# A state-space block and a routed expert layer on one core: y_cross and y_back by pairs, fewer small VectorE operations, new orders in the pair loop

### What is the reference?

```python
dA = dt * A;  dAcs = cumsum(dA, chunk)
scores  = einsum('bcihn,bcjhn->bcijh', Cc, Bc) * exp(dAcs_i - dAcs_j) * causal * dt
y_intra = einsum('bcijh,bcjhp->bcihp', scores, xc)
h[c+1]  = chunk_decay[c] * h[c] + chunk_state[c]          # scan over chunks
y_cross = einsum('bcthn,bchnp,bcth->bcthp', Cc, h_states, exp(dAcs))
y = y_intra + y_cross + xp * D_param
y = y / rms(y) * norm_w * silu(z)
x = layernorm(x + y @ W_out.T)

logits = -sum((x[:, :, None] - keys)**2, -1) + x @ rw.T + rb
topv, topi = top_k(logits, 4);  w = softmax(topv)
out = layernorm(x + sum_k w[k] * (gelu(x @ w1[e_k].T + b1[e_k]) @ w2[e_k].T + b2[e_k]))
```

### What does the change do?

`y_cross` and `y_back` take both tiles of a pair in one call, with the products of tile 2m (rows 0 to 63 of the output) and tile 2m + 1 (rows 64 to 127) alternating, and stand behind both `y_intra` of the pair. The running count of chosen experts is no longer kept in bf16 by two VectorE additions (`count_chosen`) and added in by matmuls; TensorE makes the pair's own counts and one VectorE addition (`next_base`) keeps the running slot base in f32. `slots` reduces straight to integers. The sum of the gates comes from ScalarE's accumulator, in one activation for each tile. The squared inverse deviation is one more ScalarE operation in place of a VectorE one. The positions product and the orders on TensorE, VectorE and ScalarE are new; `gates` of pair s - 3 stands behind `causal0` of tile 2s - 1 and not near the step's end, and `y_scale` and `y_add` stand ahead of `causal0` of tile 2s. Removed lines begin with -, added ones with +.

```diff
@@ -585,19 +585,19 @@
                            xz[t % 4][:, g * Q:(g + 1) * Q], start=True, stop=True, skip_group_check=True)
                 m.then_inc(s1["st_mm"], 1)
 
-            def y_cross(t):
-                m_, s = t // 2, t % 2
-                if t == 0:
-                    pe.wait_ge(kb_done, 1)
+            def y_cross(m_):
+                if m_ == 0:
                     pe.wait_ge(fE_act, 1)
                     pe.wait_ge(fC_act, 1)
-                pe.wait_ge(s1["h_dve"], t * NC + 1)
-                pe.wait_ge(s1["cb_act"], t + 1)
+                pe.wait_ge(s1["h_dve"], (2 * m_ + 1) * NC + 1)
+                pe.wait_ge(s1["cb_act"], 2 * m_ + 2)
                 after(s1["y_dve"], m_)
                 for j in range(2):
                     for q in range(NC):
-                        m = mm(bank[5][s * Q:(s + 1) * Q, q * D + j * 64:q * D + (j + 1) * 64], cb[t % 4][:, j, q * Q:(q + 1) * Q],
-                               hs[t % 4][:, q, j, :], start=(j == 0 and q == 0), stop=False, skip_group_check=True)
+                        for s in range(2):
+                            m = mm(bank[5][s * Q:(s + 1) * Q, q * D + j * 64:q * D + (j + 1) * 64],
+                                   cb[(2 * m_ + s) % 4][:, j, q * Q:(q + 1) * Q], hs[(2 * m_ + s) % 4][:, q, j, :],
+                                   start=(j == 0 and q == 0), stop=False, skip_group_check=True)
                 m.then_inc(s1["yc_mm"], 1)
 
...
@@ -613,14 +613,14 @@
                                sc[t % 4][:, a % 2 * 8 + a // 2 * 2 + c_ // 2 * 4 + c_ % 2, :], start=True, stop=True, skip_group_check=True)
                 m.then_inc(s1["yi_mm"], 1)
 
-            def y_back(t):
-                s = t % 2
-                y = bank[5][s * Q:(s + 1) * Q, 0:NC * D].rearrange("p (q a c w) -> p q a c w", q=NC, a=4, c=4)
+            def y_back(m_):
                 pick = ident.rearrange("p (c z q w) -> p q c z w", c=4, z=2, q=NC)[:, :, :, 0, :]
-                pe.wait_ge(s1["yit_act"], t + 1)
+                pe.wait_ge(s1["yit_act"], 2 * m_ + 2)
                 for a in range(4):
-                    m = mm(y[:, :, a, :, :], yiT[t % 2][:, a * Q:(a + 1) * Q], pick, start=False, stop=(a == 3),
-                           skip_group_check=True)
+                    for s in range(2):
+                        y = bank[5][s * Q:(s + 1) * Q, 0:NC * D].rearrange("p (q a c w) -> p q a c w", q=NC, a=4, c=4)
+                        m = mm(y[:, :, a, :, :], yiT[s][:, a * Q:(a + 1) * Q], pick, start=False, stop=(a == 3),
+                               skip_group_check=True)
                 m.then_inc(s1["y_mm"], 1)
 
...
@@ -657,13 +654,11 @@
                 if m_ == 0:
                     pe.wait_ge(bf_done, 1)
                 pe.wait_ge(s1["msk_dve"], m_ + 1)
-                after(s1["acc_dve"], m_)
                 for q in range(NC):
-                    at_q = late[:, 288 + q * E:288 + (q + 1) * E]
-                    mm(at_q, before[:, :], msk[m_ % 2][:, q, :], start=True, stop=False)
-                    if q == 1:
-                        mm(at_q, ones16[:, :], msk[m_ % 2][:, 0, :], start=False, stop=False)
-                    m = mm(at_q, ones16[:, :], acc[m_ % 2][:, :], start=False, stop=True)
+                    mm(late[:, 288 + q * E:288 + (q + 1) * E], before[:, :], msk[m_ % 2][:, q, :], start=True, stop=(q == 0))
+                mm(late[:, 288 + E:288 + 2 * E], ones16[:, :], msk[m_ % 2][:, 0, :], start=False, stop=True)
+                for q in range(NC):
+                    m = mm(late[:, 320:320 + E], ones16[:, :], msk[m_ % 2][:, q, :], start=(q == 0), stop=(q == 1))
                 m.then_inc(s1["pos_mm"], 1)
...
@@ -709,24 +699,21 @@
 
             for s in range(1, NP):
                 tile(project_cb, 2 * s, first=4)
+                pair(positions, s - 3)
                 tile(scores, 2 * s - 1)
-                pair(skip_products, s - 1)
-                tile(y_cross, 2 * s - 2)
-                tile(y_cross, 2 * s - 1)
-                pair(positions, s - 3)
+                tile(project, 2 * s, first=2)
                 pair(y_transpose, s - 2)
-                tile(project, 2 * s, first=2)
+                tile(project_cb, 2 * s + 1, first=3)
                 pair(out_product, s - 2)
                 tile(y_intra, 2 * s - 2)
                 tile(states, 2 * s, first=2)
-                tile(project_cb, 2 * s + 1, first=3)
+                tile(project, 2 * s + 1, first=3)
+                pair(skip_products, s - 1)
                 tile(scores, 2 * s, first=2)
-                tile(project, 2 * s + 1, first=3)
-                tile(y_back, 2 * s - 2)
                 tile(y_intra, 2 * s - 1)
+                pair(y_cross, s - 1)
+                pair(y_back, s - 1)
                 tile(states, 2 * s + 1, first=3)
-                tile(y_back, 2 * s - 1)
-
 
             def rows_transpose(b):
...
@@ -784,16 +771,14 @@
 
             scores(15)
             skip_products(7)
-            y_cross(14)
-            y_cross(15)
+            y_cross(7)
             positions(5)
             y_intra(14)
             y_transpose(6)
             early_blocks()
             out_product(6)
             y_intra(15)
-            y_back(14)
-            y_back(15)
+            y_back(7)
...
             def square_sums(m_):
                 root_of_var(m_)
-                stt(out=xq[m_ % 2][:], in0=mv[m_ % 2][:, :, 1], scalar=float(D), in1=rv[m_ % 2][:], op0=ALU.mult,
+                if m_ == NP - 1:
+                    tt(rw[m_ % 2][:], rv[m_ % 2][:], rv[m_ % 2][:], ALU.mult).then_inc(rw_dve, 1)
+                    ve.wait_ge(rw_dve, 1)
+                stt(out=xq[m_ % 2][:], in0=mv[m_ % 2][:, :, 1], scalar=-float(D), in1=rw[m_ % 2][:], op0=ALU.mult,
                     op1=ALU.mult).then_inc(s1["xq_dve"], 1)
-                ve.wait_ge(s1["xq_dve"], 2 * m_ + 1)
-                tt(xq[m_ % 2][:], xq[m_ % 2][:], rv[m_ % 2][:], ALU.mult).then_inc(s1["xq_dve"], 1)
...
-            def count_chosen(m_):
-                ve.wait_ge(s1["msk_dve"], m_ + 1)
-                after(s1["pos_mm"], m_)
-                after(s1["acc_dve"], m_)
-                tt(acc1[:], acc[m_ % 2][:], msk[m_ % 2][:, 0, :], ALU.add).then_inc(s1["acc1_dve"], 1)
-                ve.wait_ge(s1["acc1_dve"], m_ + 1)
-                tt(acc[(m_ + 1) % 2][:], acc1[:], msk[m_ % 2][:, 1, :], ALU.add).then_inc(s1["acc_dve"], 1)
+            def next_base(m_):
+                now = c("ebase") if m_ == 0 else base[m_ % 2][:]
+                tt(base[(m_ + 1) % 2][:], late[:, 320:320 + E], now, ALU.add).then_inc(s1["base_dve"], 1)
 
             def place(m_):
                 ve.wait_ge(s1["pos_mm"], m_ + 1)
+                after(s1["base_dve"], m_)
+                now = c("ebase") if m_ == 0 else base[m_ % 2][:]
                 tt(pos[m_ % 2][:], late[:, 288:288 + NC * E].rearrange("p (q e) -> p q e", q=NC),
-                   c("ebase").unsqueeze(1).broadcast_to([P, NC, E]), ALU.add).then_inc(s1["pl_dve"], 1)
+                   now.unsqueeze(1).broadcast_to([P, NC, E]), ALU.add).then_inc(s1["pl_dve"], 1)
+                next_base(m_)
 
             def slots(m_):
                 ve.wait_ge(s1["pl_dve"], m_ + 1)
                 tt(ohs[m_ % 2][:], oh[m_ % 2][:], pos[m_ % 2][:].unsqueeze(2).broadcast_to([P, NC, TOPK, E]),
                    ALU.mult).then_inc(s1["ohs_dve"], 1)
-                ve.wait_ge(s1["ohs_dve"], 2 * m_ + 1)
-                ve.tensor_reduce(slf[m_ % 2][:], ohs[m_ % 2][:], AX_X, ALU.add).then_inc(s1["ohs_dve"], 1)
-                ve.wait_ge(s1["ohs_dve"], 2 * m_ + 2)
-                ve.tensor_copy(sli[:, 2 * m_:2 * m_ + 2, :], slf[m_ % 2][:]).then_inc(s1["sli_dve"], 1)
+                ve.wait_ge(s1["ohs_dve"], m_ + 1)
+                with nc.allow_low_precision("whole numbers below 2 ** 24"):
+                    ve.tensor_reduce(sli[:, 2 * m_:2 * m_ + 2, :], ohs[m_ % 2][:], AX_X, ALU.add).then_inc(s1["sli_dve"], 1)
 
             def gates(m_):
...
                 if m_ == NP - 1:
                     ve.wait_ge(ge_pool, 1)
+                    ve.tensor_reduce(gsum[m_ % 2][:], ge[m_ % 2][:], AX_X, ALU.add).then_inc(gsum_dve, 1)
+                    ve.wait_ge(gsum_dve, 1)
                 else:
                     ve.wait_ge(s1["ge_act"], m_ + 1)
-                ve.tensor_reduce(gsum[m_ % 2][:], ge[m_ % 2][:], AX_X, ALU.add).then_inc(s1["gsum_dve"], 1)
-                ve.wait_ge(s1["gsum_dve"], 2 * m_ + 1)
-                ve.reciprocal(gr[m_ % 2][:], gsum[m_ % 2][:]).then_inc(s1["gsum_dve"], 1)
-                ve.wait_ge(s1["gsum_dve"], 2 * m_ + 2)
+                ve.reciprocal(gr[m_ % 2][:], gsum[m_ % 2][:]).then_inc(s1["gr_dve"], 1)
+                ve.wait_ge(s1["gr_dve"], m_ + 1)
                 tt(rows_all[:, 2 * m_:2 * m_ + 2, RG:ROW], ge[m_ % 2][:], gr[m_ % 2][:].unsqueeze(2).broadcast_to([P, NC, TOPK]),
...
 
             for s in range(1, NP):
-                if s > 1:
-                    sum0(2 * s - 1)
```

(91 more changed lines are left out.)

9 lines of the change are left out of this document (1 added, 8 removed).

### What did one profiled run look like?

How to read it: one execution, slowest core, us unless ns; L and a number is a source line. 1 busy time by engine, 2 the same in 40 slices (tenths; PEclk the granted TensorE clock), 3 DMA queues, 4 the chain that set the end, 5 groups by cost and what they waited for, 6 DMA issues and landing times.

```text
span 336.3 us, 11210 instructions
## 1 busy us (share of the span) xinstructions
PE 283.8 (84%) x3256; PEld 256.6 (76%) x3257; DVE 207.9 (62%) x926; ACT 205.4 (61%) x721; POOL 143.8 (43%) x146
## 2 busy tenths in 40 slices
PE   3988888778687877929879899999999999997792
PEld 3977777566575765718878889999999999996571
DVE  3137567785868678656578766656565566672072
ACT  1563255562645535317767677888888888987165
POOL 2000000026355362777766777555465556343200
PEclk9976799997989789578999999999999999999899
DMA  7999800001010111133222223222222222200494
GB/s 222 278 348 396 377 7 4 2 11 62 23 51 34 38 44 29 51 86 84 77 78 65 83 77 98 71 76 69 76 63 76 68 65 69 53 26 11 151 376 97
DMA packets 25406, 33.40 MB, mean 99 GB/s; under 512 B 4315, under 2 KB 18164, under 8 KB 24976
## 3 DMA queue, kind: packets, MB, share of 16 engines
q1 hardware_dynamic: 20576, 23.36, 22.7%
q0 software_dynamic: 4352, 8.79, 7.7%
q10 hardware_dynamic: 432, 0.67, 0.8%
HBM read 21.82 MB, written 11.50 MB: 99 GB/s over the span
## 4 chain that ended last, share of the span: by engine, by line
PE 46%; DMA 5%; issue 4%; POOL 3%; DVE 2%; ACT 1%; SPq 1%; POOLq 0%; ACTq 0%; DVEq 0%
PE bank L751 16%; PE bank L773 16%; PE bank L746 4%; PE bank L735 2%; PE bank L763 2%; POOL xrows L1917 2%; DMA yrows<-shared,idi 2%; DMA w1s<-yrows 2%; PE bank L835 2%; DMA shared<-xrows 1%; PE bank L838 1%; DMA xrows<-rows_all,sli 1%; DVE shared L971 1%; PE bank L653 0%; POOL yrows L1938 0%
## 5 line engine op out<-in xcount | busy, mean ns | idle before, releaser
L1917 POOL DMA_INDIRECT xrows<-rows_all,sli x64 | 63.0, 985 | 105.6 <-issue 81.2
L1938 POOL DMA_INDIRECT yrows<-shared,idi x72 | 75.8, 1053 | 57.1 <-ACT shared L1843 32.0
L1822 ACT ACTIVATE shared<-bank,shared 128x128 f32<-128x128 f32 x256 | 72.9, 368 | 19.3 <-PE bank L751 19.3
L751 PE MATMUL bank<-shared 128*128 128x128 f32 x512 | 69.5, 279 | 5.5 <-issue 5.5
L751 PEld LDWEIGHTS bank<-shared 128*128 128x128 f32 x512 | 63.4, 195 | 7.5 <-issue 7.1
L773 PE MATMUL bank<-w2s,shared 128*128 x512 | 67.9, 276 | 0.7 <-DVE shared L1489 0.4
L773 PEld LDWEIGHTS bank<-w2s,shared 128*128 128x128 f32 x512 | 62.3, 192 | 1.1 <-issue 1.1
L1475 DVE COPY shared<-w1s 128x644 f32 x64 | 32.8, 512 | 28.4 <-issue 27.0
L1843 ACT ACTIVATE shared<-shared,idg 128x128 f32<-128x128 f32 x72 | 29.9, 417 | 9.2 <-DVE shared L1489 7.8
L735 PE MATMUL bank<-cst,shared 128*128 128x128 f32 x72 | 20.5, 285 | 6.7 <-DMA shared<-xrows 6.7
L1807 ACT ACTIVATE shared<-bank 128x128 f32<-128x128 f32 x72 | 20.6, 286 | 7.9 <-PE bank L735 7.9
(11 more groups left out here) (231 smaller groups left out, 499.1 us busy)
## 6 DMA issues: line engine op xcount, KB each, us to landing
shared<-xrows SPq DMA_DIRECT2D x64, 70.0 KB
w1s<-in_w1T SPq DMA_DIRECT2D x1, 4128.0 KB, 24.8
w2s<-in_w2T SPq DMA_DIRECT2D x1, 4096.0 KB, 22.9
w1s<-yrows SPq DMA_DIRECT2D x8, 512.0 KB, 7.4
yrows<-shared,idi POOLq DMA_INDIRECT x72
xrows<-zrow SPq DMA_DIRECT2D x1, 1120.0 KB, 13.9
xp_all<-in_xp SPq DMA_DIRECT2D x1, 1024.0 KB, 7.2
w1s<-in_b SPq DMA_DIRECT2D x1, 1024.0 KB, 21.8
```

The source lines that it names most:

```text
L751: m = mm(hidden_bank(u)[:, f * P:(f + 1) * P], w[:, f * P:(f + 1) * P], xbT[u][:, :], start=True, stop=True)
L1822: m = act(hT[u][:, f * P:(f + 1) * P], hidden_bank(u)[:, f * P:(f + 1) * P], ACT.Gelu, bias=w[:, F + f:F + f + 1])
L1917: po.indirect_dma_start(out=xrows, out_offset=bass.IndirectOffsetOnAxis(ap=sli[:, g, k:k + 1], axis=0), in_=rows_all[:, g, :], in_offset=N ...
L1938: po.indirect_dma_start(out=yrows, out_offset=bass.IndirectOffsetOnAxis(ap=idi[r][:, 0:1], axis=0), in_=yw[r][:, :], in_offset=None, bound ...
```

### What were the times without the change?

| | before |
|---|---|
| time, median of 3 | 340.12 us (336.31 to 340.53) |
| the profiled execution's own time | 338.18 us |
| its span | 336.3 us |
| TensorE busy, matmuls | 283.8 us (84%) |
| VectorE busy | 207.9 us (62%) |
| ScalarE busy | 205.4 us (61%) |
| GpSimd busy | 143.8 us (43%) |
| granted TensorE clock, mean | 0.927 of full |

### What did the forecast say?

No engine fills the pair loop; afterwards experts nearly fill TensorE, so the first blocks' start sets the end. Gains 5.7 + 4.9 = 10.6 us, less 0.6 for pair 6's gates and Gelu table: 340.1 - 10.0 = 330.1, called 330; range 323 to 337 us.

### Faster or slower?

Change in run time: -9.6%.

The kernel after takes 306.5 us, the median of 10 runs (303.9 to 308.2); the kernel before takes 339.35 us in 10 runs beside it (336.2 to 341.55). The ratio is 0.904, 95% interval 0.900 to 0.908: 32.85 us less.

The account below looks back on a forecast made before the run.

Parts of the forecast that it names:

- The loop's gain: Pair loop: shorter products and fewer VectorE operations, partly given back by new waits, save 0.7 us a pair, 4.9 us over seven.
- In the pair loop no engine is full: Pair loop, about 50 to 140 us: a pair takes about 15.2 us, work passing between TensorE, VectorE and ScalarE.
- VectorE's work: Pair loop: VectorE loses about four net operations of some 0.16 us; ScalarE gains some in work that has slack.
- The pair of products: y_cross and y_back on TensorE: if products in the two array halves overlap, up to half goes, 1.2 us a pair.
- The earlier start of the experts: Passage to the experts: gates near the slots end pair 4's sends about 8 us earlier; loads start about 5.7 us earlier.
- the next condition: Start of the expert loads: after the sends they wait for the block table, complete at 140.1 us against 145.8 us.
- The way to the other side: Pair loop: late y_cross and y_back make VectorE wait at y_scale before causal0, 1.5 us a step; 345 us; slower 0.05.
- The clock: Granted TensorE clock: the forecast's lower bound has it held, along with the whole 1.2 us a pair.

### Why was the prediction wrong in size?

The direction was right, and the time, 330 us with a range of 323 to 337, was 23.5 us too high. The main cause of the measured 306.5 us is the new order of VectorE's operations in the pair loop, together with the TensorE order that it needs. With the three old orders put back into the kernel after, it took 330.5 us, so the orders are worth 24 of the 33 us; 5.8 us of this is one move, the earlier gates, most of it behind the loop. With VectorE's order alone put back the kernel took 326.9 us, and with only the start of VectorE's step put back 321.3 us.

**The loop's gain, "I count 0.7 us a pair, over seven pairs 4.9 us": this is the step that failed.** It priced the shorter products and the fewer operations and counted the new orders as nothing but a risk of new waits. Six pairs went from 88.31 to 62.61 us, 4.3 us a pair. With the old orders, the paired products and the fewer operations, together with a granted clock that was 1.00 in place of 0.86 to 0.89, gave 1.2 us a pair (81.32 us); in the one full pair in which both kernels were granted 1.00 they gave 0.4 us (13.57 against 13.95 us), less than the 0.7 us predicted. The orders gave 3.1 us a pair more. Before, VectorE did `place`, which TensorE's `y_transpose` waits for, behind a chain of four dependent carry operations and two causal products of 0.68 us each. TensorE stood 1.8 us a pair there, with `project` queued behind, and VectorE then stood 3.9 us in three pairs for `project`. Both waits were to be read from the trace of before, at the start of each step, and neither was in the sum. With only the start of VectorE's step put back, a pair took 12.12 us where the clock was 1.00, against 10.55 us, and the other full pairs, granted 0.87 or 0.88, took 13.0 to 13.9 us.

**"In the pair loop no engine is full" was true, and the wrong thing was made of it.** TensorE was busy 79% of three pairs (36.44 of 46.15 us) and VectorE 74% (33.94 us). A loop in which the fullest engine has a fifth of its time idle waits on the order of the handoffs; the least that a reordering can reach is the busy time of the fullest engine. That was 12.1 us a pair at a measured 15.4 us, with TensorE granted 0.89, so some 3 us a pair were open to a reordering. At a granted 1.00 and with the paired products TensorE's busy time was 9.9 us a pair even in the old orders, which left VectorE's 11 us as the floor and 4 us open. After, VectorE is busy 96% (29.84 of 31.18 us).

**VectorE's work: "loses about four net operations of some 0.16 us".** Its busy time fell by 1.4 us a pair, from 11.3 to 9.9. With the old orders and the fewer operations it was 32.02 / 3 = 10.7 us, so about 0.6 us is the missing work, as predicted, and 0.7 us is order alone. The start of VectorE's step put back alone brought 0.2 us of it back, and the rest of the step 0.4 us. The likely reason, which no run takes by itself: an operation that needs the one in front of it started only after its end (four carry operations in a row started 0.33 to 0.42 us apart, with records of 0.28 to 0.29 us), while one between them that needs neither overlapped them.

**The pair of products: "up to half goes: 1.2 us a pair".** Too high, and on an engine that had stopped mattering. With the products tile by tile at the same places the kernel took 308.1 us against 306.5, with overlapping intervals; TensorE's busy time in the two groups rose by 0.5 us a pair, and the pair by 0.13 us.

**The earlier start of the experts, 5.7 us: near, though two steps to it were off.** From pair 6's `y_add` to the first hidden product it became 4.7 us shorter. With the gates put back late alone the kernel took 312.3 us, 5.8 us more, 3.9 us of it in this passage, and GpSimd's last send of pair 4 was on the chain again. The prediction had the sends of pair 4's rows end 8 us earlier; against `y_add` 6 the last one was issued 5.0 us earlier (4.0 us behind it in place of 9.0), since the gates of pair 4 were done only 2.7 us behind its slots and GpSimd was still sending pair 3. And the next condition was named wrongly: it was not the block table, done at 110.8 us, but a `y_intra` that ended at 112.2 us. The last send, issued at 109.88 us, landed at about the same moment. That both came close to the time meant for the table is luck: the first loads of expert rows were released 6.3 us behind `y_add` 6 in place of 11.4, 5.1 us earlier.

**The way to the other side** (`y_back` late, so that VectorE waits at `y_scale`) didn't happen: VectorE has one wait of 0.2 us in three pairs.

**The clock, which the prediction only took as held or not.** The granted clock in three pairs of the loop rose from 0.89 to 1.00. With the start of VectorE's step put back, TensorE stood 1.86 us in one pair, and the next 3.3 us were granted 0.53, close to the 1.2 GHz level; eight projection products took 1.91 us there, against 1.16 us in the kernel after at a granted 1.00. That pair took 13.14 us; the pair before it, with a stand of 1.88 us and a clock that stayed at 1.00, took 12.12 us. So in most pairs the late handoff was paid twice, and the second payment was about 1 us. The Trainium skill, page "TensorE: Matmul & The Clock Gate", section "Part 1: The HAM clock gate (the "warmup" mystery)", says that the array's clock is halved or full by how busy TensorE has been; the trace agrees on the two levels (0.50 and 1.00 in the stretches around that stand), and shows that the stand alone didn't decide. The clock isn't the cause of what the orders gave: with all three orders old it was 1.00 in the first five pairs, and a pair was still 13.4 us. It goes with most of the 7.0 us between that kernel and the one before: 6.6 us of them lie in the four pairs whose clocks differed. Why the clock held in the one and not in the other stays open.

### What carries over to other kernels?

When several engines share a loop and none is above four fifths busy, compare the measured turn with the busy time of the fullest engine; the difference is about what an order can give, and more if the clock rises with it. Compare experiments pair by pair at the same granted clock before dividing a gain among its parts. Look for the operation that another engine waits on longest, and ask what stands in front of it on its own engine that nobody waits for: here small handoffs were moved ahead of large products and into the gaps of a dependent chain. Orders of two engines often have to be changed together, and once one engine is full (VectorE at 96%, and GpSimd's eight sends of 1.26 us in a turn of 10.4 us), shortening the others brings almost nothing.

### What did the runs show of the hardware?

A stand of 1.8 us at the same instruction of each turn was followed by a granted clock of 0.53 in one order, and by no change (1.00 through three pairs) in another; within one kernel a stand of 1.86 us was followed by the low clock and one of 1.88 us was not. Mean clocks in three pairs of 0.89, 0.84, 0.91 and 1.00 came from kernels in which TensorE waited 1.4 to 1.9 us a pair at that instruction, so the size of this second cost couldn't have been told from the wait alone.

The Trainium skill, page "VectorE: DVE Perf Modes", section "🔬 The DRAIN you can't avoid", says that the next operation starts only when the pipe has emptied, semaphore or not, and that one that isn't held (another section has the conditions) starts earlier. In this trace independent operations do start earlier (one of 0.18 us at 85.92, the next at 86.03). The carry operations in a row, each of which needs the one before it and waits for its semaphore, stood 0.33 to 0.42 us apart for 0.28 to 0.29 us of work. The new order, with other work between them, took 0.7 us a pair less of VectorE's busy time for the same instructions. Whether the dependence or the semaphore has this price wasn't separated.

GpSimd's indirect sends mostly take 0.96 us each with 0.30 us between them; eight make 10.1 us, which by this estimate is the next bound of a pair of 10.4 us.
